# One-hot products over 64 destinations from each group's first one, and a three-term sum in one instruction

## The diff under test

The bounds table now holds the group's least destination and one past its greatest, instead of the numbers of blocks, and the base is the least destination itself. The loops step by 64 destinations, so the one-hot has 64 columns instead of 128, both products have 64 columns and lie side by side in PSUM, and the two accumulators are one tensor, to which one addition of 2 x 64 columns is made. The dot product's two additions of 256 elements become one reduction over the three components of 768 elements; the multiplication that needed the second addition now waits for the reduction alone.

```diff
+WIDE = P // 2
+LAST = (NB + 1) * P - WIDE
...
+        dve.tensor_copy(self.bounds[:, :, 0], self.least[:]).then_inc(self.step, 1)
+        dve.tensor_copy(self.base[:], self.least[:]).then_inc(self.step, 1)
+        dve.wait_ge(self.step, 3)
+        dve.tensor_scalar(self.bounds[:, :, 1], self.most_in[:], 1.0, None, ALU.add).then_inc(self.step, 1)
...
-        hot = sb("hot", [P, 2, T, P])
+        hot = sb("hot", [P, 2, T, WIDE])
...
-                    with pe.Fori(first, past):
+                    with pe.Fori(first, past, WIDE):
...
-                            pe.matmul(sums[:, of, 0:P], msg_ad[:, slot % 2, t, :], hot[:, of, t, :],
+                            pe.matmul(sums[:, of, 0:WIDE], msg_ad[:, slot % 2, t, :], hot[:, of, t, :],
...
-                            mm = pe.matmul(sums[:, of, P:2 * P], msg_bc[:, slot % 2, t, :], hot[:, of, t, :],
+                            mm = pe.matmul(sums[:, of, WIDE:2 * WIDE], msg_bc[:, slot % 2, t, :], hot[:, of, t, :],
...
-                    dve.tensor_tensor(acc_ad[:, at, :], acc_ad[:, at, :], sums[:, of, 0:P], ALU.add)
-                    dve.tensor_tensor(acc_bc[:, at, :], acc_bc[:, at, :], sums[:, of, P:2 * P], ALU.add
+                    dve.tensor_tensor(flat[:, :, at], flat[:, :, at],
+                                      sums[:, of, 0:2 * WIDE].rearrange("p (k d) -> p k d", k=2), ALU.add
...
-                    dve.tensor_tensor(dot[:], ge[:, :, 0], ge[:, :, 1], ALU.add).then_inc(chain_sem, 1)
+                    dve.tensor_reduce(dot[:], ge[:].rearrange("p t k u -> p t u k"), AX.X, ALU.add
+                                      ).then_inc(chain_sem, 1)
...
                     dve.wait_ge(chain_sem, base + 4)
-                    dve.tensor_tensor(dot3[:], dot[:], ge[:, :, 2], ALU.add).then_inc(chain_sem, 1)
-                    dve.wait_ge(chain_sem, base + 5)
-
-                    dve.tensor_tensor(msg_bc[:, b, :, 0:MUL], w[:, :, 3 * MUL:4 * MUL], dot3[:], ALU.mult
+
+                    dve.tensor_tensor(msg_bc[:, b, :, 0:MUL], w[:, :, 3 * MUL:4 * MUL], dot[:], ALU.mult
...
-                    with dve.Fori(first, past) as blk:
+                    with dve.Fori(first, past, WIDE) as at:
...
-                        dve.tensor_tensor(hot[:, to], c.iota[:, None, 0:P].to_broadcast([P, T, P]),
-                                          rel[:, :, None].to_broadcast([P, T, P]), ALU.is_equal
+                        dve.tensor_tensor(hot[:, to], c.iota[:, None, 0:WIDE].to_broadcast([P, T, WIDE]),
+                                          rel[:, :, None].to_broadcast([P, T, WIDE]), ALU.is_equal
```

More of the change, by code:

```diff
@@ L305, in __init__ @@
         self.most_in = sb("bt_most_in", [P, TC], I32)
-        self.most_block = sb("bt_most_block", [P, TC], I32)
         self.bounds = sb("bt_bounds", [P, TC, 2], I32)
@@ L320, in store @@
         c = self.c
-        sp.wait_ge(self.step, 7)
+        sp.wait_ge(self.step, 6)
         with self.nc.allow_non_contiguous_dma(reason="a table of a few numbers per partition"):
@@ L985, in convolve_rest @@
         rel = sb("rel", [P, T])
-        hot = sb("hot", [P, T, P])
+        hot = sb("hot", [P, T, WIDE])
+        flat = acc[:].rearrange("p b n -> p (b n)")
         sums = ctx.enter_context(nc.psum_tensor(f"{name}_sums", [P, 512], F32))
@@ L1030, in _ @@
                     dve.load([first, past], c.bounds[0:1, bass.ds(g * 2, 2)])
-                    with dve.Fori(first, past) as blk:
+                    with dve.Fori(first, past, WIDE) as at:
                         dve.wait_ge(rel_ready, rels)
-                        dve.tensor_tensor(hot[:], c.iota[:, None, 0:P].to_broadcast([P, T, P]),
-                                          rel[:, :, None].to_broadcast([P, T, P]), ALU.is_equal).then_inc(hot_ready, 1)
+                        dve.tensor_tensor(hot[:], c.iota[:, None, 0:WIDE].to_broadcast([P, T, WIDE]),
+                                          rel[:, :, None].to_broadcast([P, T, WIDE]), ALU.is_equal
+                                          ).then_inc(hot_ready, 1)
                         dve.reg_add(visits, visits, 1)
                         dve.wait_ge(hot_ready, visits)
-                        dve.tensor_scalar(rel[:], rel[:], float(-P), None, ALU.add).then_inc(rel_ready, 1)
+                        dve.tensor_scalar(rel[:], rel[:], float(-WIDE), None, ALU.add).then_inc(rel_ready, 1)
                         dve.reg_add(rels, rels, 1)
                         dve.wait_ge(sums_ready, visits)
-                        dve.tensor_tensor(acc[:, blk, :], acc[:, blk, :], sums[:, 0:P], ALU.add
+                        there = bass.ds(dve.snap(at, min_val=0, max_val=LAST), WIDE)
+                        dve.tensor_tensor(flat[:, there], flat[:, there], sums[:, 0:WIDE], ALU.add
                                           ).then_inc(sums_added, 1)
@@ L1056, in _ @@
                         for t in range(T):
-                            mm = pe.matmul(sums[:, 0:P], rows[:, t, :], hot[:, t, :], start=t == 0, stop=t == T - 1)
+                            mm = pe.matmul(sums[:, 0:WIDE], rows[:, t, :], hot[:, t, :], start=t == 0, stop=t == T - 1)
                         mm.then_inc(sums_ready, 1)
@@ L1367, in _, with product_edges @@
                 staged_steps(dve, [residual, normalise])
-def product_edges(nc, c, table, edges, attr, scalars, acc_ad, acc_bc):
+def product_edges(nc, c, table, edges, attr, scalars, acc):
     ctx = ExitStack()
@@ L1394, in product_edges @@
         dot = sb("dot", [P, T, MUL])
-        dot3 = sb("dot3", [P, T, MUL])
         msg_ad = sb("msg_ad", [P, 2, T, D])
@@ L1562, in _ @@
             def _(dve):
-                dve.memset(acc_ad[:], 0.0)
-                dve.memset(acc_bc[:], 0.0)
+                dve.memset(acc[:], 0.0)
                 dve.memset(sums[:], 0.0).then_inc(cleared, 1)
@@ L1575, in _ @@
                 dve.reg_mov(rels, 0)
-                dve.reg_mov(before, NB)
+                dve.reg_mov(before, LAST)
                 dve.reg_mov(side, 0)
                 dve.reg_mov(side_before, 1)
-                LINKS = 5
+                LINKS = 4
+                flat = acc[:].rearrange("p k b n -> p k (b n)")
                 def add_sums():
-                    at = dve.snap(before, min_val=0, max_val=NB)
+                    at = bass.ds(dve.snap(before, min_val=0, max_val=LAST), WIDE)
                     of = dve.snap(side_before, min_val=0, max_val=1)
@@ L1644, in body @@
                         dve.reg_add(rels, rels, 1)
-                        dve.reg_mov(before, blk)
+                        dve.reg_mov(before, at)
                         dve.reg_mov(side_before, side)
@@ L1883, in gnn_kernel @@
             second_nodes(nc, c, x, acc, x1_dram, table_2, skip_dram)
[L1884 to L1887, removed]
+        with nc.sbuf_tensor("acc_2", [D, 2, NB + 1, P], F32) as acc:
+            product_edges(nc, c, table_2, edges, attr, scalars, acc)
+            last_nodes(nc, c, acc[:, 0], acc[:, 1], x1_dram, skip_dram, out)
 WEIGHTS = ["L0_gnn_W1", "L0_gnn_b1", "L0_gnn_W2", "L0_gnn_b2", "L1_gnn_W_sc0", "L1_gnn_W_sc1", "L1_gnn_W_l1_0",
```

## The computation

```python
g0 = f0[edge_src]
g1 = f1[edge_src]
outA = wA * g0 * e0
outB = wB * jnp.einsum('euk,ek->eu', g1, e1) / SQRT3
outC = (wC * g0)[..., None] * e1[:, None, :]
outD = wD[..., None] * g1 * e0[..., None]
seg = lambda v: jax.ops.segment_sum(v, edge_dst, num_segments=n)
mA, mB, mC, mD = (seg(outA) * inv, seg(outB) * inv, seg(outC) * inv, seg(outD) * inv)
```

## The kernel as it stood

| what | value |
| --- | --- |
| measured time | 9016.29 us median (9000.91 to 9017.93) |
| profiled execution: time, span | 8996.89 us, 8995.1 us |
| granted TensorE clock, mean | 0.943 |
| busy, whole span | PE 7553.9, DVE 5673.4, ACT 4089.0, POOL 3715.6 us |
| from 5000 to 6000 us, inside the tensor product | PE 791.27, DVE 650.18, ACT 262.97, POOL 773.25 us; PEclk 0.92 |
| one-hot (L1639), from 4600 to 8800 us | x486, mean 1277 ns |
| the two additions of the dot product (L1615, L1621), same window | x391, mean 425 and 418 ns |
| additions to the accumulators (L1586, L1587), same window | x486, mean 277 and 275 ns |

### Profiler output for the unedited kernel

One profiled execution on the slowest core, in us unless ns is written; L12 is line 12 of the kernel. 1 busy time (PEld: TensorE's weight loads), 2 busy tenths in 40 slices (PEclk: granted clock), 3 DMA queues, 4 the chain that ended last, 5 costly groups with the idle time before them and its releaser, 6 DMA issues. The chain is left out here.

```text
span 8995.1 us, 138894 instructions
## 1 busy us (share of the span) xinstructions
PE 7553.9 (84%) x40688; PEld 5693.6 (63%) x40689; DVE 5673.4 (63%) x13989; ACT 4089.0 (45%) x7196; POOL 3715.6 (41%) x3586
## 2 busy tenths in 40 slices
PE   1799999979999979999778777777777877777774
PEld 1333333337888868888667666667767766766674
DVE  4899999974333343333566666666666666666666
ACT  1677777756666646666522222222222222222224
POOL 6100000000000010000177777777777777777774
PEclk9999999989999989999989999999999999999997
DMA  1344444445555445555532222222222222222223
GB/s 31 64 95 98 97 93 92 98 111 157 143 143 142 133 143 142 143 143 142 162 85 76 75 75 75 76 76 76 76 76 74 77 76 76 76 76 76 75 74 99
DMA packets 630137, 880.49 MB, mean 98 GB/s; under 512 B 199533, under 2 KB 516940, under 8 KB 623456
## 3 DMA queue, kind: packets, MB, share of 16 engines
q1 hardware_dynamic: 500478, 495.87, 20.3%
q0 software_dynamic: 116640, 374.64, 17.4%
q10 hardware_dynamic: 12738, 6.40, 0.3%
HBM read 681.29 MB, written 195.26 MB: 97 GB/s over the span
## 5 line engine op out<-in xcount | busy, mean ns | idle before, releaser
L1450 POOL DMA_INDIRECT t_rows<-table,t_ends x3224 | 3343.3, 1037 | 1009.3 <-issue 961.2
L1551 PE MATMUL t_sums<-t_hot,t_msg_ad 128*128 x8000 | 1259.3, 323 | 907.4 <-DVE t_hot L1639 907.2
L1551 PEld LDWEIGHTS t_sums<-t_hot,t_msg_ad 128*128 128x128 f32 x8000 | 1163.1, 231 | 1236.0 <-issue 1236.0
L894 ACT ACTIVATE c_wide_act<-c_raw 128x1000 fp32r<-128x1000 uint8 x1400 | 1454.4, 1041 | 693.7 <-PE c_sums L964 693.7
L946 DVE CAST c_wide_dve<-c_raw 128x1000 fp32r<-128x1000 uint8 x1400 | 768.7, 551 | 1382.2 <-PE c_sums L964 1382.2
L964 PE MATMUL c_sums<-c_wide_act,c_parts 128*128 128x500 f32 x5600 | 1505.0, 391 | 74.2 <-DVE c_parts L930 67.2
L1462 ACT ACTIVATE t_scal_t<-t_turned 128x512 f32<-128x512 f32 x403 | 240.7, 597 | 2695.4 <-PE t_turned L1510 2695.4
L678 ACT ACTIVATE a_a_sb<-a_sums 128x980 bf16<-128x980 f32 x1250 | 1246.6, 997 | 426.9 <-PE a_sums L661 426.8
L634 DVE TENSOR_SCALAR a_key_hot<-a_key_tab,key_t 128x490 bf16<-128x490 f16 x5000 | 1334.8, 333 | 0.0
L661 PE MATMUL a_sums<-a_key_hot,a_lo_hot 128*128 128x490 bf16 x5000 | 1310.3, 373 | 9.2 <-DVE a_key_hot L634 9.2
L964 PEld LDWEIGHTS c_sums<-c_wide_act,c_parts 128*128 128x128 f32 x5600 | 1057.3, 189 | 296.9 <-issue 84.5
(11 more groups left out here) (205 smaller groups left out, 6741.8 us busy)
## 6 DMA issues: line engine op xcount, KB each, us to landing
c_raw<-a_dram SPq DMA_DIRECT2D x700, 437.5 KB, 3.5
a_dram<-a_a_sb POOLq DMA_DIRECT2D x50, 3062.5 KB, 17.8
t_scal<-in_edge_attr SPq DMA_DIRECT2D x403, 256.0 KB
t_rows<-table,t_ends POOLq DMA_INDIRECT x3224
t_ends<-in_edges SPq DMA_DIRECT2D x403, 8.0 KB
t_attrs<-in_edge_attr SPq DMA_DIRECT2D x403, 16.0 KB
table<-n_out SPq DMA_DIRECT2D x24, 256.0 KB, 2.3
n_xin<-in_x SPq DMA_DIRECT2D x24, 256.0 KB, 3.4
```

The lines of the kernel that those rows point to most:

```text
L894: act.activation(to, of, ACT.Copy).then_inc(act_wide, 1)
L1450: pool.indirect_dma_start(out=rows[:, slot, t, :], out_offset=None, in_=table, in_offset=bass.IndirectOffsetOnAxis(ap=ends[:, slot, t:t + ...
L1551: pe.matmul(sums[:, of, 0:P], msg_ad[:, slot % 2, t, :], hot[:, of, t, :], start=t == 0, stop=t == T - 1)
```

## Forecast, written ahead of the run

GpSimd's back-to-back gathers were taken to bound the tensor product. Shorter holds, about 0.2 x 403 = 80 us, and some 5 us at the stage's end gave 9016 - 85, about 8930 us, range 8725 to 9045 us.

## Timing with the edit

New time over old: 0.9834, so faster.

The changed kernel takes 8862.40 us (8858.68 to 8865.12) where the kernel before takes 9013.42 us in the same comparison: ratio 0.9834, 95% interval 0.9817 to 0.9851, or 151 us less. The profiled executions have spans of 8995.1 and 8856.9 us.

A forecast was written before the change was run, and what follows sets the result against it.

The forecast's parts named there:

- the product of message C: VectorE product at L1617 (L1619 after the change), started 2.92 us after a group's first product before the change.
- GpSimd sets the pace, and VectorE's and TensorE's saved work counts for nothing by itself: Tensor product: gathers fill 4201 of 4200 us; removed work, some 1.3 us per group on VectorE, is off the path.
- A gather is held until the VectorE product ends: GpSimd gathers: one meeting a running VectorE product lasts until it ends; excess 0.74 us per group, at most 300 us.
- The second visits go, and their holds with them: Tensor product groups: second visits vanish, each with a one-hot of 1.2 us more for gathers to collide with.
- The reduction pushes message C's product into a gather that it missed: VectorE, L1617: a reduction of about 0.96 us starts this product half a microsecond later, into a gather missed before.
- one hold of 0.5 to 0.6 us per group: Gathers under the new order: about one such hold in either phase seen, saving about 0.2 x 403 = 80 us.
- 5 us more at the stage's end: End of the tensor product stage: some 5 us saved besides the 80 us from holds.
- The way that I gave to a slower kernel: Every group has two holds (0.45 + 0.41 us) plus a one-hot touch: 85 us more, 9100 us; slower by over 0.2%: 0.18.

## Looking back

### Why the prediction was right, and where it was wrong

**The main cause.** In the tensor product the end is set by GpSimd, which issues 3224 indirect gathers one after the other. A gather takes 0.944 us, unless VectorE is inside an instruction with two operands in SBUF, and past its first moments, about 0.13 us after the gather's start; then it is held and ends 0.81 to 0.83 us after that instruction does. (The 0.13 us are 0.944 less 0.81; I call that point the gather's request. That the gather asks for something there is inferred from these lengths.) The change moved these instructions out from under the gathers' requests: the gathers' busy time fell from 3343.3 to 3182.7 us, by 161 us, and the kernel from 9013 to 8862 us, by 151 (the rest of the profiled span grew by 22 us, 17 of them ahead of the tensor product). Of the holds that went, 121 us had been made by the product of message C and 46 us by the one-hot matrix.

The Trainium skill, "SBUF — State Buffer", section "Who interferes with whom", says that a VectorE instruction with two SBUF inputs contends with a GpSimd instruction that reads SBUF, and that one with at most one SBUF input, outside the two-port modes, does not. The gathers here read their row numbers from a tile in SBUF, and the runs agree: with a spare product of 1.49 us per group, whose result nothing uses, the kernel took 9210 us when both operands lay in SBUF and 8833 us when one lay in PSUM, and the 1.03 us reduction, which reads one operand from SBUF, held no gather in the change, though 393 requests fell into it, most of them 0.88 to 0.90 us after its start.

**GpSimd sets the pace, and VectorE's and TensorE's saved work counts for nothing by itself: right.** 600 us of extra VectorE work with a PSUM operand left the ratio to the kernel before at 0.9831, where the change alone has 0.9834. Over the eight kernels traced the span moves over 378 us, and the span less the gathers' busy time over 29 us. The size of the saved work was a little off: 436 us or 1.08 us per group, where I had said 1.3; the reduction, for one, takes 1.03 us and not 0.96.

**A gather is held until the VectorE product ends: right**, and it needed the runs to say which instructions do it: those that read two operands from SBUF, not all.

**The second visits go, and their holds with them: right about the holds, wrong as a gain.** With one visit per group and nothing else changed (spans of 128 from the group's own first destination, two additions) the kernel took 9033 us against 9013, a ratio of 1.0016. The one-hot's holds fell from 97 to 11, but in 378 groups instead of 297 the first product now held a gather; why more groups settle there was not isolated.

**The reduction pushes message C's product into a gather that it missed: wrong for nearly all groups, and this is the step that failed.** I judged by the rarer kind of group, 90 of 403 before, whose C product barely touched a gather (which then took 0.97 us). For that kind the step holds: in the change C's product holds a gather by 0.66 us in 13 such groups, but only these 13 are left. In the common kind, about 300 groups before and 385 after, C's product had held a gather by 0.41 us and the reduction moves it off that gather. The sum is this, in us after the start of the first product: that product ends at 0.96, the gather held by it ends at 1.77, and the following ones, 1.25 apart, make their requests at about 2.2, 3.45 and 4.7. C's product ran from 2.92 to 3.87 and held the second of them; with the reduction ahead of it, it runs from 3.52 to 4.47, between two requests. The half-width one-hot runs from 5.08 to 5.77 and also fits between 4.7 and 5.94; the full-width one would run to 6.31.

**The size: half of what came.** I priced one hold of 0.5 to 0.6 us per group, a saving of about 0.2 us per group or 80 us, and 5 us more at the stage's end. Those 5 us did not come: from the end of the last gather to the end of the span it is 165 us before and 170 after. One hold per group was right (385 by the first product in 403 groups), but it was 0.33 us long, and all holds together came to 139.2 / 403 = 0.35 us per group instead of 0.74 (299.8 / 403). The saving was 0.40 us per group, 161 us. The measured 8862 us lies within the range of 8725 to 9045 us and 68 us below the forecast of 8930. The way that I gave to a slower kernel, two holds in every group, had its first half: the groups did settle where the first product holds a gather, but the second hold was gone.

**The parts are worth half the gain, or less than nothing, alone.** As ratios to the kernel before: windows of 64 with the two additions kept, 0.9919. The reduction with blocks of 128 and second visits, 1.0214, as it moved the 1.23 us one-hot onto a request, 495 times, and C's product still held gathers for 128 us, in groups of the rarer kind. The reduction and one visit per group with the full-width one-hot, 1.0060. The whole change, 0.9834. Only the reduction in front of C's product together with a one-hot short enough to fit the next gap gave the whole gain.

What stays open is what fixes the start of a group's first product against the gathers. It waits for rows, and lies mostly 0.43 to 0.54 us ahead of a gather's start in the change and 0.03 to 0.10 us behind one in the kernel whose spare product has both operands in SBUF; in the kernel with windows of 64 and two additions one execution took 8861 us and four took 8910 to 8916. No run isolated it.

### What to carry to other kernels

When GpSimd issues indirect gathers back to back, compare the duration of the short ones with the mean: the excess is time on the path. Look in the timeline for the VectorE instruction that ends a fixed time before each long gather ends, and move that instruction, shorten it, or let it take one operand from PSUM; its own busy time is irrelevant while VectorE waits for rows. Price such a change with its neighbours, since every instruction behind the one that moves shifts too: here each part alone gained half, nothing or minus 2%.

### What the runs showed of the hardware that was not expected

- A request in the first moments of a two-operand product is not held. In the kernel before, 400 gathers made theirs 0.15 to 0.17 us after the start of a one-hot, and none was held; in the changed kernel the gathers held by a group's first product came 0.37 us or more after its start. There it is VectorE that loses a little: these one-hots took 1.29 us (median), and the 97 that held a gather 1.23 us.
- The granted TensorE clock fell where TensorE had fewer instructions. From 5000 to 6000 us it was 0.92 before, and in the change:

```profile
5000.00:6000.00 1000.00, 856.59 (x4452) 747.37 (x4451) 570.39 (x1067) 274.07 (x970) 763.81 (x776) 0.78 0.30 78
```

  TensorE was busy 856.59 us of the 1000 with 4452 instructions at a granted clock of 0.78, where it had been busy 791.27 us with 5008 before. It cost nothing here, as the gathers set the pace; what lowered the clock was not tried.
